# One slot one-hot operation for all tiles of a round, in the second and third spline convolution of a four-layer graph network

## The diff under test

For the first 61 rounds of the second conv and all rounds of the third, the compares of one tile each (`tensor_scalar`, iota against one column of slots, 128 x 128) are replaced by one `tensor_tensor` over the tiles of the round, 128 x 512 or 128 x 1024, both operands broadcast. The other rounds of the second conv already use it.

```diff
-            def slot_compares(to, lo, r, n):
-
-                for j in range(n):
-                    last = ts(to[:, j, :], iota1, lo[:, r * n + j:r * n + j + 1], None, ALU.is_equal)
-                last.then_inc(s.slot_oh, n // G)
-
             def conv2_round_adds(r):
...
-                slot_compares(oh[r % 4], lo1_s, r, G)
+                one_hot_slots(oh[r % 4], lo1_s[:, at], 1)
...
             def conv3_round(r):
...
-                slot_compares(oh2[h], lo1_s, r, LG)
+                one_hot_slots(oh2[h], lo1_s[:, at], 2)
```

## The computation

```python
def spline_conv(x, row, col, basis, idx, W, b):
    z = jnp.einsum('ni,kio->nko', x, W).reshape(N * K, Fout)
    gathered = z[col[:, None] * K + idx]               # 8 rows of z for each edge
    msg = jnp.einsum('es,eso->eo', basis, gathered)    # their weighted sum
    out = jax.ops.segment_sum(msg, row, num_segments=N)
    deg = jax.ops.segment_sum(jnp.ones_like(msg[:, 0]), row, num_segments=N)
    return out / jnp.maximum(deg, 1.0)[:, None] + b
...
h = jax.nn.elu(spline_conv(h, row, col, basis, idx, stn1_w, stn1_b))
h = jax.nn.elu(spline_conv(h, row, col, basis, idx, stn2_w, stn2_b))     # "second conv", 64 features
h = jax.nn.elu(h @ stn3_w + stn3_b)
t = h @ stn4_w + stn4_b
new_pseudo = jnp.clip(pseudo + t[col] - t[row], 0.0, 1.0)
basis2, idx2 = spline_basis(new_pseudo)
return spline_conv(x, row, col, basis2, idx2, conv_w, conv_b)            # "third conv", 32 features
```

## The kernel as it stood

| | before |
|---|---|
| median of 3 runs | 4937.72 us (4937.38 to 4944.15) |
| profiled execution | 4937.58 us, its span 4935.7 us |
| mean granted TensorE clock | 0.589 |
| busy share: PE / DVE / ACT / POOL | 51% / 58% / 22% / 61% |
| chain that ended last: POOL / DVE / issue / PE / DMA | 39% / 24% / 17% / 12% / 6% |

### Its profile

How to read it: one execution, slowest core, us unless ns; L and a number is a source line. 1 busy time by engine, 2 the same in 40 slices (tenths; PEclk the granted TensorE clock), 3 DMA queues, 4 the chain that set the end, 5 groups by cost and what they waited for, 6 DMA issues and landing times.

```text
span 4935.7 us, 52090 instructions
## 1 busy us (share of the span) xinstructions
PE 2516.3 (51%) x13254; PEld 1928.2 (39%) x13255; DVE 2843.5 (58%) x5426; ACT 1071.7 (22%) x1901; POOL 3028.3 (61%) x2994
## 2 busy tenths in 40 slices
PE   6993215666656665997785555431000058723223
PEld 4983104533323333995443444420000046523223
DVE  7778827666655665998886999961000664411001
ACT  0220100055555552664441000010000001100000
POOL 7777776017777775776552777756777201077775
PEclk9675558877776776555555555555555555555555
DMA  3000020058878878667994777630001000010001
GB/s 102 4 3 2 3 38 13 0 234 321 323 295 319 317 305 285 185 186 255 397 376 163 218 217 208 192 79 10 13 13 13 4 0 0 0 15 12 12 12 12
DMA packets 194568, 636.28 MB, mean 129 GB/s; under 512 B 85116, under 2 KB 111480, under 8 KB 181336
## 3 DMA queue, kind: packets, MB, share of 16 engines
q1 hardware_dynamic: 68600, 394.23, 20.3%
q0 software_dynamic: 125792, 239.92, 18.8%
HBM read 271.92 MB, written 362.04 MB: 128 GB/s over the span
## 4 chain that ended last, share of the span: by engine, by line
POOL 39%; DVE 24%; issue 17%; PE 12%; DMA 6%; ACT 1%; POOLq 1%; DVEq 0%; SPq 0%; ACTq 0%
POOL arena L797 9%; POOL rec_dram L717 9%; POOL arena L779 7%; POOL arena L690 6%; POOL msg_dram L728 5%; DMA arena<-z_dram,arena 4%; PE psum L1404 4%; DVE psum L1801 2%; PE psum L1164 2%; DVE arena L2002 2%; DVE arena L1801 2%; DVE arena L1818 2%; POOL arena L742 2%; POOL arena L755 2%; DVE psum L1809 1%
## 5 line engine op out<-in xcount | busy, mean ns | idle before, releaser
L742 POOL DMA_INDIRECT arena<-z_dram,arena x416 | 431.3, 1037 | 267.1 <-issue 107.8
L755 POOL DMA_INDIRECT arena<-z_dram,arena x416 | 434.9, 1045 | 226.9 <-issue 135.0
L797 POOL DMA_INDIRECT arena<-x_dram,arena x416 | 448.7, 1079 | 185.9 <-issue 126.4
L1670 DVE TENSOR_TENSOR arena<-arena 128x512 f32<-128x512 f32 (+1 forms) x251 | 228.7, 911 | 534.0 <-PE psum L1161 532.6
L779 POOL DMA_INDIRECT arena<-x_dram,arena x416 | 416.8, 1002 | 190.2 <-issue 130.8
L717 POOL DMA_INDIRECT rec_dram<-arena x392 | 425.7, 1086 | 139.2 <-issue 127.2
L690 POOL DMA_INDIRECT arena<-in_x_dram,arena x392 | 420.8, 1074 | 119.5 <-issue 119.5
L728 POOL DMA_INDIRECT msg_dram<-arena x392 | 398.1, 1016 | 131.4 <-issue 118.0
L909 ACT COPY arena<-psum 128x640 f32<-128x640 f32 (+2 forms) x550 | 380.6, 782 | 277.7 <-PE psum L1222 277.7
L1161 PE MATMUL psum<-arena 128*128 128x32 f32 x832 | 180.1, 401 | 417.8 <-DMA arena<-x_dram,arena 417.8
L1222 PE MATMUL psum<-arena 64*128 64x512 f32 (+1 forms) x1000 | 319.2, 663 | 108.7 <-ACT arena L909 80.4
(11 more groups left out here) (277 smaller groups left out, 6458.6 us busy)
## 6 DMA issues: line engine op xcount, KB each, us to landing
z_dram<-arena SPq DMA_DIRECT2D x100, 2560.0 KB
z_dram<-arena SPq DMA_DIRECT2D x100, 800.0 KB, 7.9
arena<-key_dram SPq DMA_DIRECT2D x52, 512.0 KB, 5.7
arena<-z_dram,arena POOLq DMA_INDIRECT x832
arena<-x_dram,arena POOLq DMA_INDIRECT x832, 2.4
msg_dram<-arena SPq DMA_DIRECT2D x17, 416.0 KB
arena<-msg_dram SPq DMA_DIRECT2D x1, 7072.0 KB, 20.5
arena<-in_x_dram,arena POOLq DMA_INDIRECT x392
```

Of the source, the lines that this page charges most:

```text
L742: pool.indirect_dma_start(g_ring[r % 2][:, j * 8 * HID:(j + 1) * 8 * HID], None, z2_dram, bass.IndirectOffsetOnAxis(idx_of[:, at:at + 1], 0))\
L755: pool.indirect_dma_start(g3_ring[r % 2][:, j, :], None, z3_dram, bass.IndirectOffsetOnAxis(idx_of[:, at:at + 1], 0))\
L797: pool.indirect_dma_start(xs[:, t, :], None, x3_dram, bass.IndirectOffsetOnAxis(src_d_i[:, t:t + 1], 0), bounds_check=NP - 1, oob_is_err=F ...
```

## A guess before measuring

The prediction took VectorE as the full engine in both loops, with GpSimd close behind and TensorE close early in the second conv. It counted 8 us plus 13 us, together 21 us, giving 4917 us, range 4900 to 4934.

## On the chip

New time over old: 1.0070, so slower.

| | before | after |
|---|---|---|
| median | 4937.55 us (4934.52 to 4944.15, 4 runs) | 4973.39 us (4968.94 to 4975.97, 4 runs) |
| ratio, 95% interval | | 1.0070 (1.0052 to 1.0087) |
| profiled execution, its span | 4937.58 us, 4935.7 us | 4968.94 us, 4966.8 us |
| VectorE busy, instructions | 2843.5 us, 5426 | 2805.8 us, 4879 |
| GpSimd busy, instructions | 3028.3 us, 2994 | 3072.1 us, 2994 |

The kernel became 36 us slower, where 21 us faster had been forecast. VectorE did get its relief. It is GpSimd, whose instructions were not touched, that became busier.

The account below looks back on a forecast made before the run.

Parts of the forecast that it names:

- a forecast 0.43 us a round of the third conv: Third conv: one 1024-element operation, next starting after 1.14 us, replaces eight compares holding VectorE 1.57 us; saves 0.43 us a round.
- the one that counted 13 us for the third conv: Third conv: of 22 us VectorE relief only 13 us counted, limited by the last eight rounds and GpSimd's pace.
- The second part of that step: Third conv, rounds before the last eight: can shorten, but only to GpSimd's 10.0 us plus occasional longer gathers.
- The 8 us of the second conv: Second conv: 0.18 us saved in each of 61 rounds, 11 us, counted as 8 because TensorE and GpSimd run close.
- The strongest way to the other side: Long two-operand operation slows some 660 gathers by 0.06 us each: 40 us, half regained, about 4957 us; slower kernel 0.08.

## Review

### Why the prediction was wrong

The cause of the slower kernel: in the third conv, GpSimd's gathers set the pace, and a gather that starts while VectorE runs an operation with two inputs from SBUF is held until that operation ends. GpSimd set it before the change already: its gathers (434.9 us) and the pauses between them in which it waited for no other engine (135.0 us) filled 569.9 of the 572.8 us from the first to the last. The change put one more such operation, 1.22 us long, into each of 52 rounds, in place of eight compares of 0.2 us. The 416 gathers there went from 434.9 to 467.1 us of busy time (+32 us), the stretch from the first to the last of them from 571.8 to 608.0 us (+36 us), and the kernel from 4937.55 to 4973.39 us. With the one-hot unchanged in length and place, but one input read from PSUM, the gathers took 428.4 us and the kernel 4928.2 us, against 470.9 us and 4971.57 us for its partner with that input in SBUF; the kernel before took 4931.41 us on that chip. So neither the length of the one-hot alone nor a late release of its result costs the time: what holds a gather for long is an operation that is long and reads two inputs from SBUF.

Why the loss was so large for one operation a round: the gathers fall into step with it. A gather held by the first product ends 0.90 us after the second product starts (3003.24 and 3002.34 in the trace after), the next one starts 0.30 us later, and these 1.20 us are just longer than the 1.13 us after which the second product gives way to the one-hot. So the next gather starts some 0.07 us into the one-hot and is held for nearly all of it. Of the 36 gathers that started beside a one-hot, 31 took over 1.9 us, and 29 of these came right behind a gather held by the first product. (The other 12 of the 43 gathers of 1.9 to 2.05 us started in the second product.) With compares in that place a gather took 0.97 us on average, and with eight short operations of two SBUF inputs 1.09 us, for it got in after one or two of them. With those eight short operations the third conv's gathers took 441.2 us and the kernel 4947.61 us, against 4931.41 us for the kernel before on the same chip.

The Trainium skill, "SBUF — State Buffer", section "Who interferes with whom", says that a VectorE instruction with two SBUF inputs contends with a GpSimd instruction that reads SBUF, because the second input comes through a read interface that the two engines share. The trace agrees: 1.97 us with two inputs in SBUF, 0.94 us with one. The same section of the Trainium skill infers, for `tensor_tensor`, that GpSimd's making of DMA descriptors isn't touched; these gathers, which read their row numbers from SBUF, were held all the same, and no run here tells apart whether that reading or the making of descriptors waited.

Point by point:

- That VectorE is relieved, by a forecast 0.43 us a round of the third conv, was right: overlapping durations were not subtracted. From the start of the compares or the one-hot to the next operation VectorE took 1.64 us a round before and 1.14 us after, on average of the 52 rounds, so the relief was about 0.5 us.
- The step that failed is the one that counted 13 us for the third conv, because rounds "can shorten only to GpSimd's 10.0 us plus its occasional longer gathers". It took VectorE for the engine that paces the rounds and left GpSimd half a microsecond of room, 10.0 us against rounds of about 10.5 us. Over the whole third conv a round took 11.0 us, and GpSimd's gathers with their pauses 10.96 us of it (569.9 us / 52): there was hardly any room. And it took GpSimd's pace as given, whatever VectorE does. The longer gathers were not occasional: of the 58 of the third conv that took over 1.1 us before the change, 43 had met one of the two products, operations with two SBUF inputs (1.49 us from 3012.98, for example). The other 15 started during a `tensor_scalar` of 128x1024 in bf16 (L1890) and took about 1.15 us, so gathers are a little longer beside an operation with one tensor input too; that was not tried apart. Reading what VectorE ran at each gather of over 1.1 us would have shown it before the change.
- The second part of that step fell too. Even with the one-hot's hold taken away, by the operand in PSUM, the kernel was at ratio 0.9997 (0.9987 to 1.0006) to the one before. VectorE's 95% busy was not the limit, GpSimd was, and the time that VectorE gains it spends waiting for gathered rows: 60.0 us in the third conv of that kernel and 94.5 us after the change itself, against 32.3 us before.
- The 8 us of the second conv didn't come: its rounds 0 to 60 took 353.8 us and then 354.9 us, and the kernel with the long operation in the third conv alone, at 4970.67 us, lost as much as the whole change. Over all traces these rounds took 351.6, 353.8 and 354.6 us with compares and 352.5, 353.6 and 354.9 us with the long operation, so its worth there is not clear of the differences between executions. Undisturbed rounds did shorten, from 5.62 to 5.49 us (starts of VectorE's second product and of its one-hot in neighbouring rounds, near 2185 us), which over 61 rounds would be 8 us; VectorE's waits for gathered rows rose from 7.0 to 17.6 us, which can give it back. What makes those rows late was not tried apart.
- The strongest way to the other side was named: gathers made slower by the two-operand operation, 0.06 us on each of 660, half of it given back, 4957 us, with a chance of 0.08. The mechanism was right; its size was 32 us / 416 = 0.08 us on each gather, in the third conv only, and not spread evenly but about 1 us on each of 36 gathers. None of it was given back, as GpSimd left no room for VectorE's gain: the stretch grew by 36 us. The growth is uneven, 1.3 us a round in the first eight rounds, 0.5 us in the 35 that follow and 0.9 us in the last eight; why was not tried apart.

### What to carry to other kernels

Where GpSimd issues gathers at its own limit, look at what VectorE runs beside them: an operation with both tensor inputs in SBUF holds back a gather that starts during it, and the busy mean of the gathers tells what that costs. Merging short scalar compares into one long broadcast operation shortens VectorE's work and can lengthen the kernel; here short operations let a gather in between, and one operand in PSUM took the hold away. An engine that is 95% busy need not be the limit: add up the other engine's busy time and its issue pauses over the whole loop, and if they fill it, relief of the first one is worth nothing.

### What the runs showed of the hardware

- A long two-input operation (1.22 us) held a gather 1.03 us beyond its 0.94 us; the hold ends with that operation, even where the next operation of VectorE follows at once: the first product held a gather (1.80 us), which then ran beside the second product.
- Eight operations in a row of the same kind, 128 elements each, held a gather by 0.09 and 0.17 us in the rows shown (1.03 and 1.11 us), 0.14 us on average of 91 gathers, and 0.39 us at most.
- Reading one input of the same operation from PSUM left VectorE's duration at 1.22 us and the gather beside it at 0.94 us (0.945 us on average of 39).
- A `tensor_scalar` of 128x1024 in bf16, with one tensor input, went with gathers of about 1.15 us (15 of the 17 that started in it before the change), while a `tensor_reduce` over 128x600 in f32, also with one input, left all 34 at 0.945 us on average.
